# Query-key weights in loads of four heads, latents ahead of the second query load, and scores begun between the key transposes

### What does this kernel compute?

```python
x = x + L0_xattn(layernorm(x), ctx_512, ...)

def L0_xattn(hidden_q, kv_c, Wq, w_kc_q, w_kc_kv, W_qr, W_kr, Wo):
    q_hk = (hidden_q @ Wq.T).reshape(b, s, H, K)
    q_big = einsum('bshk,hkq->bshq', q_hk, w_kc_q)
    kv_rope = kv_c * cos + rotate_half(kv_c) * sin
    q_r = einsum('bshq,hqr->bhsr', q_big, W_qr)
    k_r = einsum('bld,hdr->bhlr', kv_rope, W_kr)
    scores = einsum('bhsr,bhlr->bhsl', q_r, k_r)
    attn = softmax(scores)
    ctx_c = einsum('bhsl,bld->bhsd', attn, kv_rope)
    ctx_lat = einsum('bhsd,hkd->bshk', ctx_c, w_kc_kv)
    return ctx_lat.reshape(b, s, H * K) @ Wo.T
```

### What was edited?

The query-key weights come in four loads of four heads' pairs instead of two. The latents of batch 0 are loaded ahead of the query weights of heads 4 to 7. VectorE's rope is split into two parts of four tiles, with the low parts of the first queries between them. On TensorE the idle products at the start go from 10 to 16, and 3 and 6 more are placed around the first `latent_queries`; half of `project_weights` stands ahead of the norm's transposes; only the first key transposes stand ahead of score 0, and the others between scores 0, 1 and 2. Two pieces of the interleaved work move behind the loop. SyncE's wait for `s_const` moves to just ahead of the latents.

```diff
@@ -262,10 +262,10 @@
         self.t2 = sb(first, "t2", [DK, HEADS, 2, DC])
         self.qT = sb(first, "qT", [DK, HEADS, TOK])
         self.wq = sb(first, "wq", [P, 2, HC, PAIRS * DK])
-        self.wkcq = sb(first, "wkcq", [CC, 2, 2, PAIRS, DK])
-        self.wqr = sb(first, "wqr", [CC, 2, 2, PAIRS, RR])
-
-        self.s_aw, self.s_ctx_in = ([sem(f"{n}{i}") for i in range(2)] for n in ("aw", "ctx_in"))
+        self.wkcq = sb(first, "wkcq", [CC, 4, 2, 4, DK])
+        self.wqr = sb(first, "wqr", [CC, 4, 2, 4, RR])
+
+        self.s_aw, self.s_ctx_in = [sem(f"aw{i}") for i in range(3)], [sem(f"ctx_in{i}") for i in range(2)]
         self.s_wq = [sem(f"wq{n}") for n in range(3)]
         self.s_wkr, self.s_prod = ([sem(f"{n}{i}") for i in range(2)] for n in ("wkr", "prod"))
         self.s_rope = [sem(f"rope{i}") for i in range(3)]
@@ -296,23 +296,30 @@
 
     def loads(self, sp):
         src = self.core.src
-        sp.wait_ge(self.core.s_const, 1)
         def latents(b):
 
             sp.dma_start(self.raw[b][:, 0:KT - 1, :],
                          src["ctx"][b, 0:(KT - 1) * P, :].rearrange("(p t) d -> p t d", t=KT - 1)).then_inc(self.s_ctx_in[b], 16)
             sp.dma_start(self.raw[b][0:KLAST, KT - 1, :], src["ctx"][b, (KT - 1) * P:KEYS, :]).then_inc(self.s_ctx_in[b], 16)
-        sp.dma_start(self.wkcq[:, 0], src["wkcq"][0]).then_inc(self.s_aw[0], 16)
-        sp.dma_start(self.wqr[:, 0], src["wqr"][0]).then_inc(self.s_aw[0], 16)
-        for n in range(2):
+        def key_query(q):
+
+            sp.dma_start(self.wkcq[:, q], src["wkcq"][q]).then_inc(self.s_aw[min(q, 2)], 16)
+            sp.dma_start(self.wqr[:, q], src["wqr"][q]).then_inc(self.s_aw[min(q, 2)], 16)
+
+        def query(n):
 
             cols = slice(4 * n * DK, (4 * n + 4) * DK)
             sp.dma_start(self.wq[:, 0, :, cols], src["wq"][0][:, :, cols]).then_inc(self.s_wq[n], 16)
+        for q in (0, 1):
+            key_query(q)
+        query(0)
         sp.dma_start(self.wkr[:, 0:4], src["wkr"][0]).then_inc(self.s_wkr[0], 16)
         sp.dma_start(self.table[:], src["rope_table"]).then_inc(self.s_ctx_in[0], 16)
+        sp.wait_ge(self.core.s_const, 1)
         latents(0)
-        sp.dma_start(self.wkcq[:, 1], src["wkcq"][1]).then_inc(self.s_aw[1], 16)
-        sp.dma_start(self.wqr[:, 1], src["wqr"][1]).then_inc(self.s_aw[1], 16)
+        query(1)
+        for q in (2, 3):
+            key_query(q)
         sp.dma_start(self.wkr[:, 4:8], src["wkr"][1]).then_inc(self.s_wkr[1], 16)
         sp.dma_start(self.wq[:, 1], src["wq"][1]).then_inc(self.s_wq[2], 16)
         latents(1)
@@ -329,20 +336,20 @@
 
     def rope(self, eng, part):
 
-        b, t0, t1 = ((0, 0, 8), (0, 8, KT), (1, 0, KT))[part]
+        b, t0, t1 = ((0, 0, 4), (0, 4, 8), (0, 8, KT), (1, 0, KT))[part]
         half, n = DC // 2, t1 - t0
         raw, prod, table = (t[:, t0:t1] for t in (self.raw[b], self.prod[b].rearrange("p i t d -> p t i d"), self.table))
         pairs = lambda x: x.rearrange("p t (i two) -> p t i two", two=2)
         freq = lambda which, i0, k: table[:, :, which, i0:i0 + k].unsqueeze(3).broadcast_to([P, n, k, 2])
         eng.wait_ge(self.s_ctx_in[b], 32 if b else 48)
-        done = self.s_prod[min(part, 1)]
+        done = self.s_prod[part // 2]
         eng.tensor_tensor(pairs(prod[:, :, 0, :]), pairs(raw[:, :, :]), freq(0, 0, half), ALU.mult).then_inc(done, 1)
         for to, at, i0 in ((0, half, 0), (half, 0, half // 2)):
             eng.tensor_tensor(pairs(prod[:, :, 1, to:to + half]), pairs(raw[:, :, at:at + half]),
                               freq(1, i0, half // 2), ALU.mult).then_inc(done, 1)
-        eng.wait_ge(done, 6 if part == 2 else 3)
+        eng.wait_ge(done, 3 * (part % 2) + 3)
         both = lambda i: prod[:, :, i, :].unsqueeze(2).broadcast_to([P, n, 2, DC])
-        eng.tensor_tensor(self.KV[b][:, t0:t1, :, :], both(0), both(1), ALU.add).then_inc(self.s_rope[part], 1)
+        eng.tensor_tensor(self.KV[b][:, t0:t1, :, :], both(0), both(1), ALU.add).then_inc(self.s_rope[max(part - 1, 0)], 1)
 
     def key_round(self, b, g):
         kts = range(4 * g, min(4 * g + 4, KT))
@@ -363,12 +370,13 @@
 
     def project_weights(self, pe, hg, j):
 
-        if j == 0:
-            pe.wait_ge(self.s_aw[hg], 32)
+        q, i = 2 * hg + j // 2, 2 * (j % 2)
+        if j % 2 == 0:
+            pe.wait_ge(self.s_aw[min(q, 2)], 64 if q >= 2 else 32)
         for cc in range(2):
             for k in range(2):
                 last = pe.matmul(self.bank_at[hg][64 * k:64 * k + 64, j * P:(j + 1) * P],
-                                 self.wqr[:, hg, cc, 2 * j + k, :], self.wkcq[:, hg, cc, 2 * j + k, :],
+                                 self.wqr[:, q, cc, i + k, :], self.wkcq[:, q, cc, i + k, :],
                                  start=(cc == 0), stop=(cc == 1))
         if j == 3:
             last.then_inc(self.s_at, 1)
@@ -391,6 +399,9 @@
         h = 4 * n + i
         if i == 0:
             pe.wait_ge(self.s_wq[min(n, 2)], 16)
+            if n == 2:
+
+                pe.wait_ge(self.s_Qlo, 2)
             if n == 3:
 
                 pe.wait_ge(self.s_kraw, 4)
@@ -414,41 +425,51 @@
 
     def weights_tensor(self, pe, norm, norm_banks):
         pe.wait_ge(self.core.s_idle, 1)
-        self.core.keep_warm(pe, self.bank_q[0], 10)
+        self.core.keep_warm(pe, self.bank_q[0], 16)
+        for j in range(2):
+            self.project_weights(pe, 0, j)
         pe.wait_ge(self.core.s_ident, 1)
         norm.tensor(pe, norm_banks)
-        for j in range(4):
+        for j in range(2, 4):
             self.project_weights(pe, 0, j)
         norm.wait_out(pe)
         for i in range(4):
             self.heads_queries(pe, 0, i, norm.xT)
         for part in range(2):
             self.key_weights(pe, 0, part)
+        self.core.keep_warm(pe, self.psS[0], 3)
+        for part in range(2):
+            self.latent_queries(pe, 0, part)
+        self.core.keep_warm(pe, self.psS[0], 6)
         for i in range(4):
             self.heads_queries(pe, 1, i, norm.xT)
-        for n in range(2):
-            for part in range(2):
-                self.latent_queries(pe, n, part)
-        for g in range(4):
-            self.keys_tensor(pe, 0, g)
+        self.keys_tensor(pe, 0, 0)
+        for part in range(2):
+            self.latent_queries(pe, 1, part)
 
         pe.wait_ge(self.s_ones, 2)
-        pe.wait_ge(self.s_Qlo, 2)
+        pe.wait_ge(self.s_Qlo, 1)
         pieces = ([(self.project_weights, 1, j) for j in range(4)] + [(self.heads_queries, 2, i, norm.xT) for i in range(4)]
                   + [(self.key_weights, 1, part) for part in range(2)] + [(self.heads_queries, 3, i, norm.xT) for i in range(4)]
                   + [(self.latent_queries, n, part) for n in (2, 3) for part in range(2)])
         for i in range(16):
             if i < 4:
                 pe.wait_ge(self.s_khi, i + 1)
+            if i == 8:
+                pe.wait_ge(self.s_Qlo, 2)
             self.score(pe, 0, i)
-            step, *args = pieces[i]
+            if i < 2:
+                for g in ((1,), (2, 3))[i]:
+                    self.keys_tensor(pe, 0, g)
+                continue
+            step, *args = pieces[i - 2]
             step(pe, *args)
-        for step, *args in pieces[16:]:
+        for step, *args in pieces[14:]:
             step(pe, *args)
 
     def keys_tensor(self, pe, b, g):
 
-        pe.wait_ge(self.s_rope[2 if b else g // 2], 1)
+        pe.wait_ge(self.s_rope[2 if b else g // 2], 2 if g == 1 and not b else 1)
         if b and g:
             pe.wait_ge(self.s_klo, 4 * b + g)
         for kt in self.key_round(b, g)[0]:
@@ -674,10 +695,11 @@
         self.weights_out(act, 0)
         self.queries_out(act, 0)
         self.key_weights_out(act, 0)
+        self.queries_high(act, 0)
         self.queries_out(act, 1)
-        for n in range(2):
-            self.queries_high(act, n)
-        for g in range(4):
+        self.keys_scalar(act, 0, 0)
+        self.queries_high(act, 1)
+        for g in range(1, 4):
             self.keys_scalar(act, 0, g)
         for g in range(4):
 
@@ -737,8 +759,8 @@
         norm.vector(dve, link)
         norm.out_vector(dve, norm_banks)
         self.rope(dve, 0)
-        for n in range(2):
-            self.queries_low(dve, n)
+        self.queries_low(dve, 0)
+        self.rope(dve, 1)
 
     def keys_vector(self, dve, b, g):
         _, c0, n = self.key_round(b, g)
@@ -810,6 +832,8 @@
     def vector(self, dve, link):
         for i in range(16):
             self.maximum(dve, 0, i)
+            if i == 1:
+                self.queries_low(dve, 1)
         self.negative_maxima(dve, 0)
         for n in (2, 3):
             self.queries_low(dve, n)
@@ -856,7 +880,7 @@
         pool.wait_ge(self.s_ones, 2)
 
     def parts_gpsimd(self, pool):
-        self.rope(pool, 1)
+        self.rope(pool, 2)
         pool.wait_ge(self.s_rope[1], 1)
         for g in range(4):
```

(8 more changed lines are left out.)

### What does the profiler show before the change?

The page is one execution under the profiler, slowest core; times in us unless marked ns, Lnnn a source line. Parts: engine busy times, 40 slices in busy tenths (PEclk is TensorE's granted clock), DMA queues, the critical chain, the costliest instruction groups (busy, mean ns, idle before and its releaser), DMA issues.

```text
span 241.4 us, 5186 instructions; the slowest of 8 cores (239.1 to 241.4 us)
## 1 busy us (share of the span) xinstructions
PE 227.0 (94%) x1633; PEld 179.9 (75%) x1638; DVE 140.3 (58%) x328; ACT 98.1 (41%) x183; POOL 128.5 (53%) x121
## 2 busy tenths in 40 slices
PE   6399999999999999999888999998999999999995
PEld 2399696766766666666665999995548579999994
DVE  3306686654559555785487674444657868734432
ACT  2005547845545444332351524536403132453340
POOL 3707692659689799840666505886704200035540
PEclk9659999999999999999999999999999999999999
DMA  6999992002999994000000003799990000087000
GB/s 96 249 330 261 375 285 87 0 3 79 287 314 307 328 301 181 0 3 0 0 3 3 3 1 130 271 344 301 312 324 21 0 1 3 4 292 295 3 0 23
DMA packets 7030, 35.12 MB, mean 145 GB/s; under 512 B 1180, under 2 KB 1756, under 8 KB 4764
## 3 DMA queue, kind: packets, MB, share of 16 engines
q1 hardware_dynamic: 7004, 34.80, 45.3%
HBM read 34.66 MB, written 0.13 MB: 144 GB/s over the span
## 4 chain that ended last, share of the span: by engine, by line
PE 83%; DVE 5%; DMA 4%; issue 4%; ACT 2%; POOL 1%; SPq 0%; DVEq 0%; ACTq 0%; POOLq 0%
PE bank L1285 22%; PE bank L530 10%; PE bank L1311 9%; PE bank L478 6%; PE bank L497 5%; PE bank L503 5%; PE bank L398 4%; DMA la_wqr<-in_wqr 4%; PE bank L370 2%; PE bank L97 2%; PE bank L410 2%; PE bank L468 2%; PE bank L562 1%; PE bank L1015 1%; PE bank L105 1%
## 5 line engine op out<-in xcount | busy, mean ns | idle before, releaser
L1334 POOL TENSOR_TENSOR down_low<-ring,down_high 128x1024 fp32r<-128x1024 f32 (+1 forms) x14 | 32.5, 2332 | 43.7 <-ACT down_high L1326 42.2
L753 DVE TENSOR_REDUCE la_nm<-bank 128x1 f32<-128x400 f32 x64 | 35.9, 572 | 22.6 <-PE bank L478 21.0
L1285 PE MATMUL bank<-xT,ring 128*128 128x128 f32 (+1 forms) x408 | 47.8, 275 | 0.0
L1285 PEld LDWEIGHTS bank<-xT,ring 128*128 128x128 f32 (+1 forms) x408 | 46.6, 191 | 0.1
L716 ACT ACTIVATE la_PT<-bank 128x512 f32<-128x512 f32 x48 | 26.8, 597 | 21.0 <-PE bank L503 19.3
L798 POOL TENSOR_TENSOR la_PS<-la_PS,la_PT 128x1024 f32<-128x1024 f32 x12 | 28.5, 2375 | 8.8 <-ACT la_PT L716 7.9
L478 PE MATMUL bank<-la_KThi,la_Q 128*128 128x400 f32 x64 | 23.3, 387 | 0.6 <-ACT la_KThi L703 0.4
L530 PE MATMUL bank<-la_PT,la_KV 128*64 128x256 f32 x192 | 23.8, 386 | 0.0
L497 PE MATMUL bank<-la_Q,la_KThi 128*128 128x512 f32 (+1 forms) x52 | 21.0, 407 | 0.0
L97 PE MATMUL bank<-idle 128*128 128x512 bf16 x71 | 18.8, 405 | 2.2 <-DVE idle L732 1.9
L503 PE MATMUL bank<-la_Q,la_KTlo 128*128 128x512 f32 (+1 forms) x52 | 20.5, 397 | 0.1
(11 more groups left out here) (245 smaller groups left out, 419.9 us busy)
## 6 DMA issues: line engine op xcount, KB each, us to landing
ring<-in_f_stream SPq DMA_DIRECT2D x13, 1536.0 KB, 12.6
la_wo<-in_woT SPq DMA_DIRECT2D x1, 2048.0 KB, 24.1
la_wkcq<-in_wkcq SPq DMA_DIRECT2D x2, 768.0 KB, 10.8
ring<-in_f_stream SPq DMA_DIRECT2D x1, 1152.0 KB, 8.5
la_wq<-in_wq SPq DMA_DIRECT2D x2, 512.0 KB, 10.4
la_wq<-in_wq SPq DMA_DIRECT2D x1, 1024.0 KB, 17.8
la_wqr<-in_wqr SPq DMA_DIRECT2D x2, 384.0 KB, 12.0
la_raw<-in_ctx SPq DMA_DIRECT2D x2, 384.0 KB
```

Source lines behind the costliest of these rows:

```text
L753: dve.tensor_reduce(self.nm[:, k, c:c + 1], self.psS[i % 2][:, 0:min(b, KEYS) - a], AX.X, ALU.max).then_inc(self.s_mx, 1)
L1285: last = pe.matmul(bank[g % 2][0:rows, i * P:(i + 1) * P], self.weight(g, i, k, c, rows), xT[:, c, :], start=(c == 0), stop=(c == HC - 1))
L1334: pool.tensor_tensor(self.ring.low[n % 3][:, 0:tiles, :], self.ring.down(n)[:, 0:tiles, :], self.ring.high[n % 3][:, 0:tiles, :].bitcast(F ...
```

### How fast was the old version?

| | us |
|---|---|
| time, median of 3 (lowest to highest) | 243.21 (242.62 to 243.35) |
| profiled execution, its own time | 242.97 |
| its span on the slowest core (core 4, mean granted clock 0.977) | 241.4 |
| span of core 0 (mean granted clock 1.000) | 239.1 |
| spans of cores 7, 3, 1 (clock 0.986 each) | 240.8, 240.5, 240.2 |
| spans of cores 2, 5, 6 (clock 0.986, 0.984, 0.986) | 239.3, 239.3, 239.2 |

### What did the forecast say?

The prediction took TensorE to bound the front. On the slowest core 3.1 us off and 2.3 us on gave about 0.8 us gained: 242.4 us, in a range of 240.8 to 244.5 us.

### Did it help?

The kernel now needs 2.8% more time.

| | before | after |
|---|---|---|
| time, median (lowest to highest), us | 242.92 (242.52 to 243.35) | 249.88 (249.02 to 249.98) |
| ratio to before, 95% interval | | 1.0285 (1.0261 to 1.031) |
| profiled execution: its time, span of the slowest core, us | 242.97, 241.4 (core 4) | 249.02, 247.5 (core 7) |
| span of core 0, granted clock 1.000 in both, us | 239.1 | 242.4 |

The change made the kernel 2.85% slower, 7 us. In all four timed executions of the changed kernel the slowest core is one with a mean granted clock of 0.979; cores at 0.999 or 1.000 end at 242.2 to 244.3 us. Of the 32 core readings in these executions 12 are at 0.979, with spans of 246.8 to 248.5 us; no other core is above 245.6 us.

What follows compares the result with a forecast made beforehand.

Steps and rivals of the forecast that it cites:

- work would be moved behind score 0: From score 0 to batch 1's transposes: nine key transposes, two key-copy waits and pieces add about 2.3 us, 13.8 to about 16.1.
- pieces that fall behind: Behind score 0: pieces of 0.59 us each, named within the together about 2.3 us of moved work.
- the clock would fall in the first waits for the loads: At the front: the clock still falls, so score 0 comes no earlier than about 24 us; part of the slower case.
- the folding lose about 1.3 us and the first queries about 1.9 us: At the front: idle products and half the folding fill the idle start, the clock stays up, and both get shorter.
- score 0 at about 22 us: Slowest core's front: score 0 starts some 3 us earlier than 25.04 us, no longer waiting for all key transposes.
- the idle products and the later load: At the front: nine idle products and later-landing query weights for heads 4 to 7 stand against the gain, given no size.
- The strongest way to a slower kernel: Clock falls in first load waits, score 0 no earlier than about 24 us, 2.3 us paid: about 244.5 us; slower 0.28.

### Why was the prediction wrong?

**The main cause.** The change begins score 0 after the first key transposes and puts the others between scores 0, 1 and 2. With that one part undone and all else kept, the kernel took 244.95 us instead of 249.88 us, 1.0036 of the time before (1.0003 to 1.0069) instead of 1.0285. It costs in two ways, and both are in the stretch from score 0 to batch 1's key transposes, which grew from 13.5 us to 17.0 us on seven cores and to 19.9 us on the slowest.

**First way: the order, 3.5 us.** The prediction saw that work would be moved behind score 0 and priced it at 2.3 us: nine key transposes at 1.1 us and two waits at 0.61 us each. It also named pieces that fall behind, but its sum has no term for them. It measured 3.5 us, and this step was mis-sized. The waits came to 1.82 us: score 1 needs a key copy by ScalarE that now begins after score 0, and ScalarE first copies queries (0.58 us on the slowest core) and then the keys (0.61 us), with TensorE idle for 0.84 us; for score 2 it is idle for 0.98 us. No run put the key copy ahead of the query copy, so what that would save stays open. Scores 0 and 2 stand 3.60 us apart on core 0, where they stood 1.90 us apart before (23.02 and 24.92 us) with two pieces of the folding between them. And two scores done early save almost nothing after that: from score 2 on it takes 13.40 us, as it took 13.47 us from score 0 before, although two scores fewer are in it. By an estimate from the starts of the loop's last scores and of the pieces behind them (0.27 us a score) they should have taken 0.54 us off. Part of what is missing shows at the loop's end: before, one of the last two scores stood among the final sixteen products of `latent_queries`, which took 1.67 us without it; now all sixteen stand behind the last score and take 1.99 us.

**Second way: the clock, about 2.9 us on the slowest core.** The prediction had no such step. It asked whether the clock would fall in the first waits for the loads, and took it as settled at full from there. On the slowest core TensorE was busy 1.49, 1.27 and 0.92 us of 2 us in the three stretches from 22 to 28 us, and then, from about 30 to 37 us, in the middle of unbroken work, the granted clock was 0.50, which is the lower of the two levels, 1.2 GHz. A folding piece took 1.05 us instead of 0.59 us, and the interval 19.9 us instead of 17.0 us. Eight idle products (matrix products that nothing reads) put into the two waits, with no work moved, kept the clock at full on all cores from there on; the kernel then took 247.64 us, 1.0169 of before (1.0118 to 1.022), with the interval still at 16.9 to 17.0 us. The same part put alone into the kernel before, with none of the new loads, brought a late fall on all eight cores and an interval of 20.9 us and more. The waits don't bring the fall every time: the other seven cores of the changed kernel's profile have the same two waits within 0.1 us, core 2 with stretches of 1.49, 1.16 and 1.02 us, and kept the clock. What decides between the cores is open; in the four timed executions 12 of 32 core readings were at 0.979, and the slowest core was one of them each time.

The Trainium skill, page "TensorE: Matmul & The Clock Gate", section "A second HAM failure mode: psum-queue depth-cycling", tells of a kernel that cycles through its PSUM banks and in which short idle times of TensorE between groups of products came often enough to make the clock go down and up again. This case's trace agrees on the slowest core, where the idle times were waits for copies: none from 20 us on was longer than 1.0 us, the two for key copies came to 1.8 us in all, and the clock fell once after them.

**The front: 0.6 us earlier instead of 3 us.** The prediction let the folding lose about 1.3 us and the first queries about 1.9 us by a clock that stays up, and put score 0 at about 22 us on the slowest core. It came at 24.40 us there, against 25.04 us before, and this step failed too. The folding did run faster: its halves took 1.09 us each on every core, where the whole took 3.4 to 3.7 us before. But behind it TensorE waited 0.5 to 1.4 us for the first query load, and on four of the eight cores the clock fell at about 12 to 13 us. So heads 0 to 3's queries took 3.21 us on the slowest core, against 2.02 us where the clock stayed up: about 0.5 us of the 1.9 us. On the slowest core these queries still ended 2.65 us earlier than before (15.76 against 18.41 us). Most of that was spent again ahead of score 0: `latent_queries` of heads 0 to 3 waited from 17.11 to 18.36 us for a copy of folded weights by ScalarE and that of heads 4 to 7 from 22.59 to 23.52 us for a copy of queries (with the first key transposes in that time), and the six idle products ahead of the queries of heads 4 to 7 stand in the chain with 1.29 us. The prediction named the idle products and the later load without a price, and had no term for these copies. Taking the six products out showed the next wait right behind them: on cores 0 to 3 the second query load, which the new order puts behind the latents, then held the queries until 18.2 to 19.6 us. With all key transposes ahead of score 0 again and the rest of the change kept, score 0 came at 23.87 to 26.48 us, against 22.82 to 25.04 us before: the rest of the change doesn't make the front earlier.

**The other side as it was told.** The strongest way to a slower kernel was put at 244.5 us: a fall of the clock in the first waits and the moved work in full. That fall did come on half of the cores, but what made it 249.88 us were the larger price of the order, a second fall that was not looked for, and a front that came out nearly as late as before.

**The sum.** Against before, by the ratios: 0.4% for loads, idle products and rope (the kernel with only the score order undone), 1.3% more for the order with the clock held up, 1.2% more for the clock, 2.85% in all; the middle figure's interval, 1.0118 to 1.022, leaves the split between order and clock open by half a percent either way. On the slowest cores' traces: score 0 0.6 us earlier (25.04 to 24.40 us), the interval to batch 1's transposes 6.3 us longer (13.64 to 19.90 us), and about 0.5 us behind them that wasn't followed up: 6.1 us of span.

### What carries over to other kernels?

Before a consumer is begun early, look at what its loop is bound by: where each step is a short consumer and a long piece of other work, an early start takes at most the consumer's own time off (here 0.07 us for two scores), and every producer that moves behind it is paid in full with its wait. Follow each wait that a new order opens through the in-order queue of the engine that ends it, with all that stands ahead there. And price several short waits in a row on TensorE not only by themselves: look at the granted clock of the stretch behind them, and try idle products in the waits before anything is concluded about the order.

### What was not expected of the hardware?

On the slowest core the clock fell about 2 us after TensorE had gone back to unbroken work: at full from 28 to 30 us, at 0.50 soon after. So the row with the low clock need not be the one with the cause. It isn't always so late: with the score order alone put into the kernel before, core 2 was at 0.54 from 24 to 26 us, while its waits still lasted (TensorE busy 1.16 of 2 us). And a fall was worth more than the waits that came before it: 1.8 us of waits for key copies, then 2.9 us lost at the lower level. Eight idle products, which compute nothing, made the kernel faster, from 1.0285 to 1.0169 of the time before.

The row of the granted clock also seems to miss a slow stretch at the start. On core 0 of the kernel before it reads 1.00 throughout, but the folding took 3.68 us there, as on core 4 at 0.50, while in the changed kernel the same products take 2 times 1.09 us. The length of a known group of products is worth reading beside the row.
